# Attention block with a gated residual: contiguous HBM tiles for O, for the residual and for the output

## The chip, the cores and the metric

The kernel runs on one Trainium2 chip, on 8 cores at once. Each core computes one of the 8 batch elements on its own; nothing passes between cores. The metric is the device time in microseconds (us) of the slowest core.

## The reference, cut to what matters

```python
# x: (8, 2048, 4096); 32 query heads, 8 key/value heads, head size 128
xn = layernorm(x)
q, k, v = xn @ Wq.T, xn @ Wk.T, xn @ Wv.T          # rope on q and k
O = softmax(causal(q @ k.T / sqrt(128))) @ v       # per head, 4 query heads share one k, v
s = O.reshape(B, S, 4096) @ Wo.T
g = silu(top-2 mixture of 4 rank-16 adapters of xn)
out = x + s * g
```

## The kernel before, in words

A core holds its 2048 tokens in four chunks `c` of `TC` = 512 tokens, transposed, with features on partitions. There are three stages, written out by hand as numbered slots that each engine's program walks through.

1. Start. `pool_load_x` and `pool_load_w` bring x (bf16 after the cast in the transfer) into `xn[c]` and the first weights; the means, variances and router values are formed while the first projections run.
2. Attention. TensorE runs the projections (`pe_eighth`, line 384, 48 weight blocks of 128 columns by 4 chunks) mixed with scores (`pe_scores`, line 461) and with the products with V (`pe_values`, line 481). Work goes in "chunks" of one row block of 128 queries by up to 1024 keys. For each: VectorE takes the maximum (line 879), ScalarE the exponential into `pr` (line 594), VectorE scales `pr` (lines 861 to 866), the SP queue issues a DMA transpose from `pr` to `ptt` (`sp_transpose`, line 994), and TensorE uses `ptt` in `pe_values` eight chunks after the scores. There are six `pr` and six `ptt` buffers; the exponential of chunk s waits for the transpose of chunk s - 6. When a unit (one head by 512 tokens) is done, ScalarE copies it from PSUM to `ost` and SP stores it to the HBM tensor `OTs` (`sp_store_o`, line 1000), for 30 of the 32 heads, 120 stores of 128 KB. The last two heads go straight to `xn`. Meanwhile POOL loads the 48 weight blocks, 1 MB each in SBUF.
3. Output. `xn[c]` is overwritten by O: 20 loads of six heads each (`pool_load_o`, line 961), 5 for each chunk c, spread over the last slots of the attention stage and held back there by a wait on the count of scores. Then 128 output tiles (`TILES`: 32 feature blocks by 4 chunks) are computed: one matmul of the adapter part (`pe_delta`, line 495), a gate, 32 matmuls over the heads (`pe_output`, line 508), and on VectorE a product (line 900, into `outst`) and the sum with the residual `xs` (line 903). SP stores the tile (`sp_output`, line 1009) and loads the residual of the tile after the next (`sp_load_xs`, line 1004); there are two `xs` and two `outst` buffers. POOL loads one block of Wo, 1 MB in SBUF, for every four tiles. The first output tiles overlap the last heads of attention.

So the order of every transfer that the change touches is fixed: O stores, residual loads and output stores are in SP's program between the DMA transposes, O loads are in POOL's between the loads of Wo.

Of the kernel before, what the change touches and what calls it, by code (L numbers as in the profile page):

```python
# [9 lines left out]
F32 = mybir.dt.float32  # L10
BF16 = mybir.dt.bfloat16
# [4 lines left out]
S = 2048  # L16
H = 4096
NHB = H // 128
NQH = 32
NKV = 8  # L20
TC = 512
NC = S // TC
# [31 lines left out]
KEPT = 2  # L54
# [68 lines left out]
def scored_by(slot):  # L123
    return sum(len([s for s in ss if s < NCHK]) for x, ss in STEPS.items() if x <= slot)


O_PIECE = 6
O_LOADS = [(0, k, 748 + 2 * k) for k in range(5)] + [(1, 0, 758), ("W", 0, 0), (1, 1, 763), (1, 2, 765), (1, 3, 767),
           ("W", 1, 0), (1, 4, 771), ("W", 2, 0)]
O_LOADS += [(2, k, 775 + 2 * k) for k in range(5)] + [(3, k, 785 + 2 * k) for k in range(5)]  # L130

# [26 lines left out]
def build_nc():  # L158
    nc = bass.Bass("TRN2", target_bir_lowering=False, dynamic_dma_scratch_size=4096)
    st = ExitStack()  # L160

    xC = nc.dram_tensor("xC", [NC, 128, NHB * TC], F32, kind="ExternalInput")
    xT = nc.dram_tensor("xT", [H, S], F32, kind="ExternalInput")
    Wblk = nc.dram_tensor("Wblk", [NOB, 128, 4096], F32, kind="ExternalInput")
    Wo_blk = nc.dram_tensor("Wo_blk", [32, 128, 4096], F32, kind="ExternalInput")
    aw_in = nc.dram_tensor("aw_blk", [128, NHB * NR], F32, kind="ExternalInput")
# [1 line left out]
    cn_in = nc.dram_tensor("consts", [128, 256], F32, kind="ExternalInput")  # L168
    cf_in = nc.dram_tensor("cf32", [128, 32], F32, kind="ExternalInput")
    tg_in = nc.dram_tensor("trig", [128, 4096], F32, kind="ExternalInput")  # L170
    outT = nc.dram_tensor("outT", [H, S], F32, kind="ExternalOutput")
    OTs = nc.dram_tensor("OTs", [NC, 128, NQH * TC], BF16, kind="Internal")

    def sem(name):
        return st.enter_context(nc.semaphore(name))

    def sb(ctx, name, shape, dt):
        return ctx.enter_context(nc.sbuf_tensor(name, shape, dt))


    xn = [sb(st, f"xn{c}", [128, NHB * TC], BF16) for c in range(NC)]
# [11 lines left out]
    with ExitStack() as p1:  # L193
# [11 lines left out]
        with ExitStack() as p1b:  # L205
# [5 lines left out]
            ost = [sb(p1b, f"ost{i}", [128, TC], BF16) for i in range(2)]  # L211
# [32 lines left out]
    with ExitStack() as p3:  # L244
        wgx = sb(p3, "wgx", [128, 4096], BF16)
        sb(p3, "gap", [128, 3 * TC], BF16)
        xs = [sb(p3, f"xs{i}", [128, TC], F32) for i in range(2)]
        outst = [sb(p3, f"outst{i}", [128, TC], F32) for i in range(2)]
# [24 lines left out]
    d_ost = [sem(f"d_ost{i}") for i in range(2)]  # L273
    d_o = [sem(f"d_o{i}") for i in range(NC)]
    d_t = [sem(f"d_t{i}") for i in range(NPT)]
    d_xt = [sem(f"d_xt{i}") for i in range(2)]
    d_out = [sem(f"d_out{i}") for i in range(2)]
# [220 lines left out]
    def pe_output(t, k, q, x):  # L498
        nb, c = TILES[k]
        if q == 0 and x == 0:  # L500
            t.wait_ge(s_gate, k + 1)
            t.wait_ge(d_wo[nb % 3], 16 * (nb // 3 + 1))
            if k == FIRST_TILE[c]:
                t.wait_ge(d_o[c], 16 * (NQH - KEPT) // O_PIECE)
        for h in range(8 * q + 4 * x, 8 * q + 4 * x + 4):
# [431 lines left out]
    def pool_load_w(g, o):  # L937
        if o >= 3:
            g.wait_ge(s_proj, LAST_PU[o - 2] + 1)
        g.dma_start(weights(o)[:], bass.AP(Wblk, ob_block(OBS[o]) * 128 * 4096, [[4096, 128], [1, 4096]])).then_inc(  # L940
            d_wk if o == 0 else d_w[o % 2], 16)
# [10 lines left out]
    def pool_load_o(g, c, k, slot):  # L952

        if k == 0:
            n = STORED - NC + c + 1
            g.wait_ge(d_ost[0], 16 * ((n + 1) // 2))
            g.wait_ge(d_ost[1], 16 * (n // 2))
            g.wait_ge(s_proj, PU_OF[(("Q", NKV - 1, 3), c)] + 1)
        g.wait_ge(s_qk, scored_by(slot))
        n = O_PIECE * TC  # L960
        g.dma_start(xn[c][:, k * n:(k + 1) * n], bass.AP(OTs, c * 128 * NQH * TC + k * n, [[NQH * TC, 128], [1, n]])).then_inc(d_o[c], 16)

    def pool_program(g):
        g.dma_start(const_sb[:], cn_in.ap()).then_inc(d_const, 16)
        g.dma_start(aw[:], aw_in.ap()).then_inc(d_aw, 16)
        pool_load_x(g, 0, range(4))
        pool_load_w(g, 0)
        pool_load_x(g, 0, range(4, 8))
        pool_load_w(g, 1)
        pool_load_x(g, 1, range(8))  # L970
        g.dma_start(trig[:], tg_in.ap()).then_inc(d_trig, 16)
        pool_load_x(g, 2, range(8))
        pool_load_x(g, 3, range(8))
        pool_load_w(g, 2)
        g.memset(bcat[64:128, :], 0.0).then_inc(s_zero, 1)
        g.memset(mids[64:128, :], 0.0).then_inc(s_zero, 1)
        g.dma_start(bcat[0:64, :], bc_in.ap()).then_inc(d_bcat, 16)
        for o in range(3, NOB):
            pool_load_w(g, o)
        for c, k, slot in O_LOADS:  # L980
            if c == "W":
                pool_load_wo(g, k)
            else:
                pool_load_o(g, c, k, slot)
        for nb in range(3, 32):
            pool_load_wo(g, nb)
# [10 lines left out]
    def sp_store_o(y, u):  # L997
        h, j = UNITS[u]
        y.wait_ge(s_oev, u + 1)
        y.dma_start(bass.AP(OTs, j * 128 * NQH * TC + h * TC, [[NQH * TC, 128], [1, TC]]), ost[u % 2][:]).then_inc(d_ost[u % 2], 16)  # L1000

    def sp_load_xs(y, k):
        nb, c = TILES[k]
        y.dma_start(xs[k % 2][:], bass.AP(xT, nb * 128 * S + c * TC, [[S, 128], [1, TC]])).then_inc(d_xt[k % 2], 16)

    def sp_output(y, k):
        nb, c = TILES[k]
        y.wait_ge(s_out, k + 1)
        y.dma_start(bass.AP(outT, nb * 128 * S + c * TC, [[S, 128], [1, TC]]), outst[k % 2][:]).then_inc(d_out[k % 2], 16)
        if k + 2 < NT:  # L1010
            sp_load_xs(y, k + 2)

    def sp_program(y):
        y.dma_start(cf_sb[:], bass.AP(cf_in, 0, [[32, 128], [1, 8]])).then_inc(d_cf, 16)
        y.dma_start(tri[:], bass.AP(cf_in, 8, [[32, 128], [1, 16]])).then_inc(d_tri, 16)
        for sl in range(4 * START, END_SLOT + 2):
            for s in STEPS.get(sl, []):
                if 0 <= s - T_LAG < NCHK:
                    sp_transpose(y, s - T_LAG)
                u = UNIT_AT.get(s - PV_LAG - 1, 4 * NQH)  # L1020
                if u < STORED:
                    sp_store_o(y, u)
                    if u == 4 * (NQH - 3):
                        y.wait_ge(s_pv, 96 * 7)
                        sp_load_xs(y, 0)
                        sp_load_xs(y, 1)
            if sl - 1 in OUT_AT:
                sp_output(y, OUT_AT[sl - 1])
        y.wait_ge(d_out[0], 16 * NT // 2)
        y.wait_ge(d_out[1], 16 * NT // 2)  # L1030
# [66 lines left out]
```

## Time and profile before

| what | us |
|---|---|
| median of 3 runs (lowest, highest) | 2899.46 (2886.41, 3311.22) |
| time of the profiled execution | 2892.1 |
| its span, slowest core (core 4) | 2890.6 |
| spans of the eight cores | 2851.7 to 2890.6 |
| TensorE busy on core 4 | 2805.1 |

The span is the time between the first and the last instruction on a core. The profile page and the rows below are of core 4 unless their line says otherwise. The run of 3311.22 us is a disturbed one. A busy time of TensorE says only that matmuls were in flight.

### The profile page before, as it was taken

Reading aid. Unit: us, or ns where it says so; the run is one execution under the profiler, and the core shown is the slowest. Engines: PE = TensorE matmul, PEld = TensorE weight load, DVE = VectorE, ACT = ScalarE, POOL = GpSimd, SP = SyncE. Lnnn points to the kernel's source line nnn. Section 1 sums busy time; section 2 is a strip of 40 time slices with the busy share of each in tenths; the row PEclk is TensorE's granted clock in tenths of the full one; section 3 lists DMA queues with packets and bytes.
Section 4 is the critical chain, followed back from the end, with each engine's and each line's share of the span. In section 5 each row is a group of like instructions: output and inputs, shape, how many; then the busy total and the mean of one; then the engine's idle time right before and its main releaser. Section 6 shows DMA issues by size and latency. Waiting matters only on the chain.

```text
span 2890.6 us, 53593 instructions; the slowest of 8 cores (2851.7 to 2890.6 us)
## 1 busy us (share of the span) xinstructions
PE 2805.1 (97%) x16969; PEld 1451.6 (50%) x17296; DVE 1791.3 (62%) x4165; ACT 1024.1 (35%) x2266; POOL 79.5 (3%) x142
## 2 busy tenths in 40 slices
PE   6999999999999999999999999988999999999999
PEld 4645555555555555555555555544444444444444
DVE  2668888788888888888888888877112111112211
ACT  0024545455555555455555555555100000000000
POOL 3000000000000000000000000000000000000000
PEclk8879999999999999999999999999999999999999
DMA  9936666666666666767776666699645454444442
GB/s 157 152 52 108 113 115 121 112 118 116 121 116 116 115 114 116 119 118 118 120 117 118 118 121 112 132 226 214 131 112 114 107 119 105 118 102 117 103 119 71
DMA packets 655860, 347.63 MB, mean 120 GB/s; under 512 B 590112, under 2 KB 605600, under 8 KB 645152
## 3 DMA queue, kind: packets, MB, share of 16 engines
q1 hardware_dynamic: 636064, 225.58, 39.7%
q0 software_dynamic: 19520, 118.60, 23.6%
q8 instruction: 145, 2.38, 0.3%
q14 instruction: 131, 1.07, 0.1%
HBM read 255.03 MB, written 49.28 MB: 105 GB/s over the span
## 4 chain that ended last, share of the span: by engine, by line
PE 87%; DMA 5%; DVE 3%; issue 3%; ACT 2%; SPq 0%; POOL 0%; DVEq 0%; ACTq 0%; POOLq 0%
PE pp L384 41%; PE pp L508 29%; PE p_o L481 7%; PE ps L461 7%; DMA ptt<-pr 3%; DMA wg<-Wblk 1%; ACT pr L594 1%; DVE negm L879 1%; PE pp L495 1%; PE pg L346 1%; SPq L994 0%; PE prt L347 0%; DVE pr L866 0%; DVE ps L877 0%; DVE pr L864 0%
## 5 line engine op out<-in xcount | busy, mean ns | idle before, releaser
L384 PE MATMUL pp<-xn,wg 128*128 128x512 bf16 x5814 | 1412.6, 383 | 11.9 <-DVE qraw L677 2.3
L384 PEld LDWEIGHTS pp<-xn,wg 128*128 128x128 bf16 x6016 | 560.7, 99 | 547.6 <-issue 46.7
L879 DVE TENSOR_REDUCE negm<-ps 128x1 f32<-128x1024 f32 (+7 forms) x768 | 701.3, 913 | 113.2 <-PE ps L461 49.4
L508 PE MATMUL pp<-xn,wg 128*128 128x512 bf16 x2756 | 626.0, 380 | 5.6 <-DVE outst L900 1.8
L594 ACT ACTIVATE pr<-ps,negm 128x1024 bf16<-128x1024 f32 (+7 forms) x512 | 473.9, 926 | 405.3 <-DVE negm L879 343.3
L900 DVE TENSOR_TENSOR outst<-pp,ost 128x512 f32<-128x512 f32 x128 | 88.5, 691 | 675.2 <-PE pp L508 658.3
L508 PEld LDWEIGHTS pp<-xn,wg 128*128 128x128 bf16 x2816 | 275.1, 98 | 327.2 <-issue 3.4
L481 PE MATMUL p_o<-ptt,vt 128*128 128x128 bf16 x4352 | 370.0, 220 | 10.5 <-ACT xn L609 6.4
L481 PEld LDWEIGHTS p_o<-ptt,vt 128*128 128x128 bf16 x4352 | 302.0, 98 | 153.9 <-issue 15.6
L461 PE MATMUL ps<-kt,qring 128*128 128x512 bf16 (+3 forms) x1260 | 358.1, 348 | 17.0 <-ACT pr L594 15.1
L625 ACT ACTIVATE ost<-pp 128x512 bf16<-128x512 f32 x120 | 71.6, 597 | 770.5 <-PE pp L495 750.7
L594 ACT ACTIVATE pr<-ps,shift 128x128 bf16<-128x128 f32 (+7 forms) x256 | 189.5, 740 | 360.0 <-DVE shift L882 359.8
L508 PE MATMUL pp<-xn,wgx 128*128 128x512 bf16 x1254 | 284.2, 379 | 1.5
L461 PEld LDWEIGHTS ps<-kt,qring 128*128 128x128 bf16 x1280 | 124.1, 98 | 174.1 <-issue 32.8
L866 DVE TENSOR_SCALAR pr<-pr,rden 128x640 bf16<-128x640 bf16 (+7 forms) x512 | 187.8, 367 | 28.2 <-DVE rden L861 0.9
L508 PEld LDWEIGHTS pp<-xn,wgx 128*128 128x128 bf16 x1280 | 124.7, 98 | 148.2
L877 DVE TENSOR_TENSOR ps<-ps,const_sb 128x128 f32<-128x128 f32 x512 | 150.5, 294 | 23.7 <-PE ps L461 18.1
L864 DVE TENSOR_SCALAR pr<-pr,ea,rden 128x1024 bf16<-128x1024 bf16 x256 | 139.9, 546 | 28.2 <-DVE rden L861 0.8
L567 ACT ACTIVATE qraw<-pp 128x512 bf16<-128x512 f32 x128 | 76.0, 594 | 87.7 <-PE pp L384 71.5
L903 DVE TENSOR_TENSOR outst<-outst,xs 128x512 f32<-128x512 f32 x128 | 88.6, 692 | 26.8 <-DVE outst L900 22.6
L594 ACT ACTIVATION_READ_ACCUMULATOR pr<-ps,negm 128x1 f32 x512 | 100.2, 196 | 0.0
L940 POOL DMA_DIRECT2D wg<-Wblk x47 | 26.7, 567 | 1770.1 <-PE pp L384 1729.1
(93 smaller groups left out, 1223.8 us busy)
## 6 DMA issues: line engine op xcount, KB each, us to landing
wg<-Wblk POOLq DMA_DIRECT2D x47, 1024.0 KB, 9.2
xs<-xT SPq DMA_DIRECT2D x128, 256.0 KB, 4.3
outT<-outst SPq DMA_DIRECT2D x128, 256.0 KB, 3.5
wg<-Wo_blk POOLq DMA_DIRECT2D x22, 1024.0 KB, 9.9
xn<-xC POOLq DMA_DIRECT2D x32, 512.0 KB, 66.1
OTs<-ost SPq DMA_DIRECT2D x120, 128.0 KB, 2.8
xn<-OTs POOLq DMA_DIRECT2D x20, 768.0 KB, 6.2
ptt<-pr SPq DMA_TRANSPOSE x768, 3.2
```

Of the source, the lines that this page charges most:

```text
L384: mm = t.matmul(p_pr[p % 2][:], weights(o)[:, hb * 128:(hb + 1) * 128], xn[c][:, hb * TC:(hb + 1) * TC], start=(hb == 0), stop=(hb == NHB ...
L461: mm = t.matmul(p_s[PS_OF[s]][:, x:x + w], lhs, kt[g % 2][:, b * 1024 + x:b * 1024 + x + w], start=True, stop=True)
L481: mm = t.matmul(p_o[:, r * 128:(r + 1) * 128], vt[g % 2][:, 8 * b + k, :], ptt[s % NPT][:, k * 128:(k + 1) * 128], start=(b == 0 and k == ...
L508: mm = t.matmul(p_pr[k % 2][:], wo[nb % 3][:, h * 128:(h + 1) * 128], xn[c][:, h * TC:(h + 1) * TC], start=(h == 0), stop=(h == NQH - 1))
L567: a.activation(qraw[p % 2][:], p_pr[p % 2][:], AF.Copy, scale=ISD).then_inc(s_pev, 1)
L594: a.activation(pr[s % NP][:, 0:nb * 128], p_s[PS_OF[s]][:, 0:nb * 128], AF.Exp, bias=bias, accum_out=den[:, k:k + 1]).then_inc(s_exp, 1)
L864: v.tensor_scalar(pr[(s - 1) % NP][:], pr[(s - 1) % NP][:], ea[:, k:k + 1], rden[:, k:k + 1], ALU.mult, ALU.mult).then_inc(s_scale, 1)
L866: v.tensor_scalar(pr[s % NP][:, 0:nb * 128], pr[s % NP][:, 0:nb * 128], rden[:, k:k + 1], None, ALU.mult).then_inc(s_scale, 1)
L877: v.tensor_tensor(p_s[PS_OF[s]][:, n - 128:n], p_s[PS_OF[s]][:, n - 128:n], maskneg, ALU.add).then_inc(s_mask, 1)
L879: v.tensor_reduce(negm[:, k:k + 1], p_s[PS_OF[s]][:, 0:nb * 128], AX.X, ALU.max, negate=True).then_inc(s_max, 1)
L900: v.tensor_tensor(o[:], p_pr[k % 2][:], gt3[k % 2][:], ALU.mult).then_inc(s_mul, 1)
L903: v.tensor_tensor(o[:], o[:], xs[k % 2][:], ALU.add).then_inc(s_out, 1)
```

## The change: what it does

Three HBM layouts change; no instruction is added or taken away, and no wait or order is altered. Each DMA moves the same bytes to and from the same SBUF addresses.

- `OTs` was [chunk][partition][head x 512]: a partition's row is 32 KB, and a store of one head writes 128 runs of 1 KB, 32 KB apart; a load of six heads reads 128 runs of 6 KB, 32 KB apart. It becomes [chunk][piece of six heads][partition][6 x 512]: the runs are as long as before, but 6 KB apart for the store, and a load reads one contiguous region of 768 KB.
- `xT` (the residual) and `outT` (the output) were [4096, 2048] in f32: a tile of 128 by 512 was 128 runs of 2 KB, 8 KB apart. They become [32][4][128][512]: a tile is one contiguous region of 256 KB.
- The host lays the input out and puts the output back accordingly.

```diff
 O_PIECE = 6
+O_PIECES = (NQH - KEPT) // O_PIECE
@@
-    xT = nc.dram_tensor("xT", [H, S], F32, kind="ExternalInput")
+    xT = nc.dram_tensor("xT", [NHB, NC, 128, TC], F32, kind="ExternalInput")
@@
-    outT = nc.dram_tensor("outT", [H, S], F32, kind="ExternalOutput")
-    OTs = nc.dram_tensor("OTs", [NC, 128, NQH * TC], BF16, kind="Internal")
+    outT = nc.dram_tensor("outT", [NHB, NC, 128, TC], F32, kind="ExternalOutput")
+    OTs = nc.dram_tensor("OTs", [NC, O_PIECES, 128, O_PIECE * TC], BF16, kind="Internal")
@@ pool_load_o
         n = O_PIECE * TC
-        g.dma_start(xn[c][:, k * n:(k + 1) * n], bass.AP(OTs, c * 128 * NQH * TC + k * n, [[NQH * TC, 128], [1, n]])).then_inc(d_o[c], 16)
+        g.dma_start(xn[c][:, k * n:(k + 1) * n], bass.AP(OTs, (c * O_PIECES + k) * 128 * n, [[n, 128], [1, n]])).then_inc(d_o[c], 16)
@@ sp_store_o
-        y.dma_start(bass.AP(OTs, j * 128 * NQH * TC + h * TC, [[NQH * TC, 128], [1, TC]]), ost[u % 2][:]).then_inc(d_ost[u % 2], 16)
+        y.dma_start(bass.AP(OTs, ((j * O_PIECES + h // O_PIECE) * 128 * O_PIECE + h % O_PIECE) * TC,
+                            [[O_PIECE * TC, 128], [1, TC]]), ost[u % 2][:]).then_inc(d_ost[u % 2], 16)
@@ sp_load_xs
-        y.dma_start(xs[k % 2][:], bass.AP(xT, nb * 128 * S + c * TC, [[S, 128], [1, TC]])).then_inc(d_xt[k % 2], 16)
+        y.dma_start(xs[k % 2][:], bass.AP(xT, (nb * NC + c) * 128 * TC, [[TC, 128], [1, TC]])).then_inc(d_xt[k % 2], 16)
@@ sp_output
-        y.dma_start(bass.AP(outT, nb * 128 * S + c * TC, [[S, 128], [1, TC]]), outst[k % 2][:]).then_inc(d_out[k % 2], 16)
+        y.dma_start(bass.AP(outT, (nb * NC + c) * 128 * TC, [[TC, 128], [1, TC]]), outst[k % 2][:]).then_inc(d_out[k % 2], 16)
```

## Rows read from the trace of the kernel before

**Rows 1.** The page's head and engine list: busy time, share, instructions.

```profile
span 2890.6 us, 53593 instructions; the slowest of 8 cores (2851.7 to 2890.6 us)
PE 2805.1 (97%) x16969; PEld 1451.6 (50%) x17296; DVE 1791.3 (62%) x4165; ACT 1024.1 (35%) x2266; POOL 79.5 (3%) x142
```

**Rows 2.** Windows, core 4: PE, PEld, DVE, ACT, POOL busy; PEclk, DMA share, GB/s.

```profile
0.00:176.00 176.00, 144.97 (x1468) 95.66 (x1487) 78.73 (x162) 6.88 (x17) 26.70 (x46) 0.83 0.83 133
176.00:1860.00 1684.00, 1664.65 (x10685) 892.30 (x10896) 1416.42 (x3460) 856.78 (x1939) 24.93 (x44) 0.99 0.67 115
1860.00:2035.00 175.00, 148.51 (x958) 78.04 (x974) 130.10 (x304) 89.95 (x193) 12.57 (x23) 0.97 0.99 209
2035.00:2885.00 850.00, 845.84 (x3861) 385.33 (x3939) 164.63 (x238) 70.45 (x118) 15.31 (x29) 1.00 0.46 110
```

**Rows 3.** Waits, core 4, 1860 to 2040 us: total us, times, longest.

```profile
ACT pr L594 <- DMA ptt<-pr: 15.3, 5, 8.6
...
PE ps L461 <- ACT pr L594: 7.8, 8, 2.1
PE p_o L481 <- ACT xn L609: 6.4, 2, 5.0
PE pp L495 <- DVE outst L900: 6.0, 5, 1.9
...
PE p_o L481 <- DMA ptt<-pr: 2.6, 1, 2.6
```

**Rows 4.** The stretch 1860 to 2035 us on core 2, columns as above.

```profile
1860.00:2035.00 175.00, 130.69 (x809) 67.89 (x823) 105.56 (x245) 74.94 (x158) 11.09 (x20) 0.91 0.98 180
```

**Rows 5.** Windows of 5 us around TensorE's longest stall, core 4.

```profile
1945.00:1950.00 5.00, 0.44 (x3) 0.00 (x0) 1.22 (x1) 1.39 (x3) 0.53 (x1) 0.75 1.21 207
1950.00:1955.00 5.00, 4.35 (x19) 2.36 (x21) 2.06 (x6) 4.08 (x9) 0.00 (x0) 0.57 0.86 249
```

**Rows 6.** DMA queues (packets, MB, share) and issues, 1860 to 2035 us, core 4.

```profile
q1 hardware_dynamic: 53819, 17.47, 58.9%
q0 software_dynamic: 3312, 18.88, 39.7%
...
xn<-OTs POOLq DMA_DIRECT2D x20, 768.0 KB, 6.2
...
ptt<-pr SPq DMA_TRANSPOSE x65, 5.7
```

**Rows 7.** The same for 2035 to 2885 us.

```profile
q1 hardware_dynamic: 34262, 62.38, 23.0%
q0 software_dynamic: 4176, 30.41, 22.5%
...
outT<-outst SPq DMA_DIRECT2D x119, 256.0 KB, 3.4
xs<-xT SPq DMA_DIRECT2D x118, 256.0 KB, 4.3
wg<-Wo_blk POOLq DMA_DIRECT2D x20, 1024.0 KB, 9.9
```

**Rows 8.** DMA queue 1, 800 to 802 us: one O store and nothing else.

```profile
q1 hardware_dynamic: 144, 0.13, 19.5%
```

**Rows 9.** DMA rate in 40 slices of 2418 to 2423 us: one output store, one residual load.

```profile
GB/s 0 0 0 0 0 0 0 115 344 426 311 459 344 279 311 213 279 328 246 213 131 82 66 49 0 0 0 0 0 0 0 0 0 0 0 0 0 0 0 0
DMA packets 288, 0.52 MB, mean 105 GB/s; under 512 B 32, under 2 KB 32, under 8 KB 288
```

**Rows 10.** The page's list of queues, whole span, queue 0.

```profile
q0 software_dynamic: 19520, 118.60, 23.6%
```

**Rows 11.** Timeline, SP: one output store and the residual load behind it.

```profile
2403.87 0.33 SPq L1009 DMA_DIRECT2D outT<-outst  x1
2404.25 0.62 SPq L1004 DMA_DIRECT2D xs<-xT  x1
```

**Rows 12.** Timeline, VectorE and TensorE, of the same tile and the second after it.

```profile
2402.25 0.69 DVE L900 TENSOR_TENSOR outst<-pp,ost 128x512 f32<-128x512 f32 x1 [5.57 <-PE pp L508]
...
2416.49 0.69 DVE L900 TENSOR_TENSOR outst<-pp,ost 128x512 f32<-128x512 f32 x1 [5.57 <-PE pp L508]
2417.36 0.69 DVE L903 TENSOR_TENSOR outst<-outst,xs 128x512 f32<-128x512 f32 x1 [0.17 <-DVE outst L900]
...
2403.56 0.38 PE L495 MATMUL pp<-mids,bcat_sb 128*128 128x512 bf16 x1
```

More of the change, by code:

```diff
@@ L1088 @@
         xc = np.ascontiguousarray(xt.reshape(NHB, 128, NC, TC).transpose(2, 1, 0, 3).reshape(NC, 128, NHB * TC))
-        m = {"xT": xt, "xC": xc}
+        xr = np.ascontiguousarray(xt.reshape(NHB, 128, NC, TC).transpose(0, 2, 1, 3))
+        m = {"xT": xr, "xC": xc}
         m.update(shared)
@@ L1094 @@
     for i in range(8):
-        out[i] = res.results[i]["outT"].T
+        out[i] = res.results[i]["outT"].transpose(0, 2, 1, 3).reshape(H, S).T
     return out
```

## The prediction, made before the changed kernel was run

> **What bounds the kernel now.** I read the page's head first, then the busy times by stage, then the waits and the DMA queues of the one stage where TensorE is not full. TensorE is busy for 2805.1 us of 2890.6 [rows 1], so all its idle time together is 85.5 us, 3.0% of the span. By stage [rows 2] the idle time of core 4 is 31.0 us in the start (176 - 144.97), 19.4 us in the 1684 us of attention, 26.5 us in the 175 us in which the last heads overlap the first output tiles, and 4.2 us in the 850 us of output. The reader should see in the same rows the DMA share: 0.67 in attention, 0.46 in output, but 0.99 in the overlap. There the transfers are the limit, and there lies nearly all that a change of HBM layout can reach. The start stage's transfers (x, the first weights, the trig table) are not touched.
>
> How the full DMA engines stop TensorE is in the waits of the overlap [rows 3]: ScalarE's exponential waits 15.3 us in five places for a DMA transpose (its `pr` buffer is not free), TensorE waits 7.8 us for the exponential, 6.4 us for the copy of a kept head (itself late through V products that need `ptt`) and 2.6 us for a transpose directly. That is 16.8 us behind slow transposes; 6.0 us more is for VectorE's product of an output tile, which is late since VectorE is full in this stretch. A transpose lands there in 5.7 us by the median [rows 6]. Core 2 has 44.3 us idle in the same stretch [rows 4], so this stage is where the cores differ most. A long stall costs something after it as well: in the 5 us in which TensorE did 0.44 us of work the granted clock was 0.75, and 0.57 in the 5 us behind it [rows 5], that is, some of that stretch ran at the 1.2 GHz level and not at 2.4.
>
> **The change part by part.** Nothing is added or moved, and no queue gets another instruction. What can change is the DMA engines' time for the same bytes. So the question is whether the strided transfers now take longer than contiguous ones. The trace has contiguous ones beside them: every weight block is one contiguous region in HBM.
>
> - *Weight block, contiguous.* In the output stage queue 0 holds only 29 of them (20 rows shown and 9 into the third buffer; 30.41 MB in SBUF) and takes 22.5% of 850 us [rows 7]: 191.3 us of all 16 engines, 6.59 us each. It reads 2.10 MB of f32, so it reads at 318 GB/s.
> - *Residual and output tiles, 2 KB runs 8 KB apart.* Queue 1 in the same window holds 237 of them, 62.38 MB, at 23.0% [rows 7]: 195.5 us, 0.825 us each for 262144 bytes, 318 GB/s. That is the weight block's rate; the stride costs nothing that can be seen.
> - *O loads, 6 KB runs 32 KB apart.* In the overlap queue 0 takes 39.7% of 175 us, 69.5 us, for 20 O loads and 3 weight blocks (18.88 MB) [rows 6]. Less 3 x 6.59 us for the weights, 49.7 us are left, 2.49 us for each 786432 bytes, 316 GB/s. Again the same rate, though here with the transposes on the engines.
> - *O stores, 1 KB runs 32 KB apart.* One of them alone took 19.5% of 2 us, 0.39 us for 131072 bytes, 336 GB/s [rows 8].
>
> The count of packets should stay as well. The whole of queue 0's 19520 packets [rows 10] is 135 transfers of 144 packets and one of 80 (the table with 64 rows), that is, one packet for each partition's row and 16 more, and that holds for the contiguous weight blocks and the strided x and O alike. The pair of output store and residual load has 288, twice 144 [rows 9]. A contiguous region on SP's queue is the one case that the trace does not show; if its rows were joined, 128 packets per tile would become fewer, which can only shorten 0.825 us.
>
> So I take zero for each of the four, as the values nearest to them (318 against 316, 318 and 336) say. The bounds: the highest rate in any slice of the isolated pair is 459 GB/s [rows 9]. If the touched transfers all ran so in the overlap, 20 O loads would take 34.3 us and not 49.7, the 18 residual and output tiles there 10.3 and not 14.9, the 4 O stores 1.1 and not 1.6: 20.5 us less of 175. The transposes would take the room, and at most the 16.8 us of core 4's waits would go (on core 2, with more idle, some 20). The other side has the same size: were the contiguous form as much slower, 20 us of transfer would be added in a stretch that is full, and TensorE would wait for them, +20 us. For small losses there is no cover here; the cover of the overlap is already used up.
>
> In attention the 116 stores take 45 us of the DMA engines' 1128 us (0.67 x 1684), 4%; a change of a third in them is hidden below the 19.4 us that are idle at all, under 0.3 us. In the output stage the transfers lie beside the matmuls: an output store issued at 2403.87 us [rows 11] must have landed when the product of the second tile after it starts at 2416.49 [rows 12], 12.6 us later, and lands in 3.4 by the median [rows 7]; a residual load issued at 2404.25 is needed at 2417.36, 13.1 us later, and lands in 4.3. So a faster transfer gains nothing there, and even twice the time costs nothing. The very last store is on the path: it is issued about 2.6 us before the end, of which its bytes are 0.8 us; 0 to 0.3 us either way.
>
> The sum is the profiled execution's own time, 2892.1 us (its span 2890.6 and 1.5 around it), plus zero: 2892 us. The median of the runs shown is 2899.5 and the lowest 2886.4, so 2892 lies between them, and three undisturbed executions spread over 13 us.
>
> [...]
>
> **The rivals.**
>
> *First: the overlap gets shorter.* The strided rows slow the engines down in a way that the shares hide (a share counts the time of packets, and the contiguous weight block may be held back by its cast). Then O loads and tiles near 459 GB/s take the 17 to 20 us out of the overlap: 2892 - 18 = 2874 us. For it speaks that this stage is full and TensorE idle there; against it the equal rates.
>
> *Second: the overlap gets longer.* A contiguous tile touches 256 KB of HBM at once and not 128 places in 1 MB; were that region served by fewer parts of the memory, the transfers would be slower, and the transposes with them: +18, 2910 us. For it: no contiguous write stands in this trace. Against it: the weight blocks read at 318 GB/s.
>
> *Third, the slow side: the output store becomes the bound.* Its place is the loop of store, landing, product (line 900) and sum (line 903) over two `outst` buffers. The product at 2402.25 ends at 2402.94, and TensorE's next matmul into that PSUM bank comes at 2403.56 [rows 12], so 0.6 us may be lost before TensorE waits: the point is a landing of 12.6 + 0.6 = 13.2 us. Behind it each further microsecond costs one per two tiles, 60 us over 120 tiles. A landing of 14.2 us at every tile would give 2952 us, slower by 2%. That is four times the 3.4 us measured, so I give it little.
>
> *Fourth: the layout is not what changes the transfers,* since rows are joined on SP's queue and the tiles go out in fewer, larger packets. That cuts packet time of the tiles alone, 4.6 us in the overlap at most: 2888 us.
>
> **How the numbers follow.** Forecast (no difference, 2880 to 2903 with the spread of the executions): 0.68, the fourth rival's 0.04 falling in the same span. First rival: 0.14. Second: 0.11. Third: 0.03. The range: 2868 to 2912 takes in the forecast and the first two rivals for the most part, with the bounds of -20 and +20 us around 2892; about 0.1 is left out, the third rival among it. A difference of 2% is 58 us, about what a measurement of this kernel can tell from no change. Faster by that would need more than two thirds of all idle time, of which 31 us is in the untouched start: 0.02. Slower by 2%: the third rival and a little of the second with the clock falling behind longer stalls: 0.04. The rest, 0.94, is within 2%.
>
> **What would show it.** In the changed profile: TensorE's busy time near 2805; in the overlap a DMA share still near 1.0, O loads at about 2.5 us of engine time, transposes landing in 5 to 6 us and 20 to 45 us of idle time by core; in the output stage queue 1 at about 23%, landings of 3 to 5 us and no wait of TensorE; packets of queue 0 and 1 unchanged at 19520 and about 636,000. The forecast is wrong if the share of queue 1 in the output stage or of queue 0 in the overlap moves by more than a tenth, or if the idle time of the overlap moves on all cores the same way by more than 10 us.

## The result, and the profile after

| | before | after |
|---|---|---|
| median of 13 runs each, us | 2897.3 | 2887.6 |
| lowest, us | 2885.1 | 2876.5 |
| profiled execution, us (span) | 2892.1 (2890.6) | 2884.7 (2883.1) |
| spans of the cores in it, us | 2851.7 to 2890.6 | 2847.3 to 2883.1 |

The ratio of the times is 0.9967, with a 95% interval of 0.9951 to 0.9983: 9.6 us (5 to 14) less. Some executions of either kernel have the cores of one die at a lower clock and take up to 540 us longer; the ratio and the means leave them out, the medians above do not.

The changed kernel's page, of its slowest core (core 2): span, engines, DMA packets and queues.

```profile
span 2883.1 us, 53920 instructions; the slowest of 8 cores (2847.3 to 2883.1 us)
...
PE 2798.5 (97%) x17296; PEld 1441.5 (50%) x17296; DVE 1790.3 (62%) x4165; ACT 1023.9 (36%) x2266; POOL 79.4 (3%) x142
...
DMA packets 655860, 347.63 MB, mean 121 GB/s; under 512 B 590112, under 2 KB 605600, under 8 KB 645152
...
q0 software_dynamic: 19520, 118.60, 23.3%
```

Not one packet more or less: queue 0 has the 19520 of [rows 10], and the total, 655860, is that of the kernel before. The stages of core 2 (busy times, granted clock, DMA share, GB/s), to hold against [rows 2] and [rows 4]:

```profile
0.00:176.00 176.00, 146.59 (x1557) 95.74 (x1558) 89.43 (x201) 10.65 (x28) 26.70 (x46) 0.95 0.82 134
176.00:1860.00 1684.00, 1673.68 (x10975) 894.34 (x10974) 1426.09 (x3476) 867.03 (x1959) 26.55 (x47) 1.00 0.68 118
1860.00:2035.00 175.00, 134.28 (x859) 69.06 (x858) 110.19 (x252) 76.32 (x162) 10.86 (x20) 0.93 1.01 188
2035.00:2877.00 842.00, 842.00 (x3903) 381.68 (x3901) 163.20 (x236) 69.85 (x117) 15.32 (x29) 1.00 0.43 110
```

Core 2 still idles 40.7 us in the overlap (44.3 in [rows 4]), while core 1, in the same execution, idles 15:

```profile
1860.00:2035.00 175.00, 160.04 (x979) 80.77 (x978) 110.05 (x250) 76.93 (x161) 11.96 (x22) 1.00 0.95 212
```

One core of one execution can't show 10 us here, so I measured each stage by its milestones on all cores. The line of the transposes gives the first and the last start, that of the O loads the first; core 2 and then core 1:

```profile
L995 SPq DMA_TRANSPOSE ptt<-pr x768: 1120/1232/19532, 171.2 to 2016.6; - x192
...
L962 POOL DMA_DIRECT2D xn<-OTs x20: 527/527/710, 1847.4 to 2005.8; - x20
```

```profile
L995 SPq DMA_TRANSPOSE ptt<-pr x768: 1103/1217/5887, 171.0 to 1980.7; - x192
...
L962 POOL DMA_DIRECT2D xn<-OTs x20: 527/527/777, 1840.6 to 1969.9; - x20
```

"The overlap" below is the time from the first O load to the last transpose: 169.2 us on core 2 and 140.1 on core 1. The mean over the eight cores, before and after: first transpose 175.2 and 171.3 us (cores 4 and 5 of the profile before started 15 us late, at a granted clock of 0.83); from there to the first O load 1676.4 and 1673.1; overlap 161.1 and 155.6; from there to the last output store 864.5 and 864.1. The output stage does not move, although its transfers landed sooner in this trace. The output stage of core 2 (queue 1 and issues, against [rows 7]; before, this core had 22.0%, and landings of 3.3 and 4.4):

```profile
q1 hardware_dynamic: 34000, 61.89, 21.6%
...
outT<-outst SPq DMA_DIRECT2D x118, 256.0 KB, 2.9
xs<-xT SPq DMA_DIRECT2D x117, 256.0 KB, 3.6
```

By the mean over the cores an output store lands in 2.5 us in this stage (3.3 before), a residual load in 3.7 (4.3).

### The profile page after: what moved, and what is told of

Its sections match the earlier page's. It is cut to its first block, busy times and chain, and to the rows that moved or that the text cites. A ratio compares the mean times of both kernels' runs of the same rounds, so it can differ in the third digit from the quotient of the medians.

```text
span 2883.1 us, 53920 instructions; the slowest of 8 cores (2847.3 to 2883.1 us)
## 1 busy us (share of the span) xinstructions
PE 2798.5 (97%) x17296; PEld 1441.5 (50%) x17296; DVE 1790.3 (62%) x4165; ACT 1023.9 (36%) x2266; POOL 79.4 (3%) x142
## 2 busy tenths in 40 slices
DMA packets 655860, 347.63 MB, mean 121 GB/s; under 512 B 590112, under 2 KB 605600, under 8 KB 645152
## 3 DMA queue, kind: packets, MB, share of 16 engines
q0 software_dynamic: 19520, 118.60, 23.3%
## 4 chain that ended last, share of the span: by engine, by line
PE 87%; DMA 6%; DVE 3%; issue 2%; ACT 1%; SPq 0%; POOL 0%; DVEq 0%; ACTq 0%; POOLq 0%
PE pp L385 41%; PE pp L509 29%; PE p_o L482 7%; PE ps L462 7%; DMA ptt<-pr 4%; DMA wg<-Wblk 1%; PE pp L496 1%; ACT pr L595 1%; DVE negm L880 1%; PE pg L347 1%; PE prt L348 0%; SPq L995 0%; DVE pr L865 0%; DVE pr L867 0%; DVE ps L878 0%
## 5 line engine op out<-in xcount | busy, mean ns | idle before, releaser
L385 PE MATMUL pp<-xn,wg 128*128 128x512 bf16 x6016 | 1433.8, 380 | 2.0 <-DVE qraw L678 2.0
L509 PE MATMUL pp<-xn,wg 128*128 128x512 bf16 x2816 | 629.5, 379 | 0.3 <-DVE ost L890 0.3
L867 DVE TENSOR_SCALAR pr<-pr,rden 128x640 bf16<-128x640 bf16 (+7 forms) x512 | 187.8, 367 | 28.2 <-DVE rden L862 0.9
L865 DVE TENSOR_SCALAR pr<-pr,ea,rden 128x1024 bf16<-128x1024 bf16 x256 | 139.8, 546 | 28.2 <-DVE rden L862 0.8
L941 POOL DMA_DIRECT2D wg<-Wblk x47 | 26.6, 565 | 1745.7 <-PE pp L385 1703.4
```

Source lines behind the costliest of these rows:

```text
L385: mm = t.matmul(p_pr[p % 2][:], weights(o)[:, hb * 128:(hb + 1) * 128], xn[c][:, hb * TC:(hb + 1) * TC], start=(hb == 0), stop=(hb == NHB ...
L509: mm = t.matmul(p_pr[k % 2][:], wo[nb % 3][:, h * 128:(h + 1) * 128], xn[c][:, h * TC:(h + 1) * TC], start=(h == 0), stop=(h == NQH - 1))
L865: v.tensor_scalar(pr[(s - 1) % NP][:], pr[(s - 1) % NP][:], ea[:, k:k + 1], rden[:, k:k + 1], ALU.mult, ALU.mult).then_inc(s_scale, 1)
L867: v.tensor_scalar(pr[s % NP][:, 0:nb * 128], pr[s % NP][:, 0:nb * 128], rden[:, k:k + 1], None, ALU.mult).then_inc(s_scale, 1)
```

## The experiments

The slowest core's time scatters by some 5 to 9 us from run to run, so beside it stands the mean span: the mean of the eight cores' spans, averaged over the executions that the ratio counts. It is steadier. The error given is the standard error of the difference from the kernel before, run on the same chip; a difference of less than two errors is not told from zero. The kernels ran in three groups, each on a chip of its own: O alone, both tiles and all; the three kernels with part of the tiles and the kernel before; and the last four of the table.

| kernel | ratio of times (95% interval) | mean span less that of before, us | overlap in its trace, us |
|---|---|---|---|
| before again | | | 168.4 |
| O alone | 0.9992 (0.9960 to 1.0024) | -1.7 +- 1.9 | 161.0 |
| both tiles | 0.9970 (0.9937 to 1.0002) | -8.3 +- 1.8 | 153.0 |
| all (the changed kernel again) | 0.9962 (0.9939 to 0.9985) | -7.9 +- 1.7 | 153.3 |
| first 12 tiles | 0.9992 (0.9964 to 1.0020) | -5.9 +- 1.4 | 156.9 |
| the other 116 tiles | 0.9992 (0.9966 to 1.0018) | -3.7 +- 1.5 | 160.0 |
| output tiles alone | 1.0029 (1.0005 to 1.0052) | +0.8 +- 1.5 | 166.8 |
| residual tiles alone | 0.9975 (0.9952 to 0.9998) | -4.4 +- 1.1 | 156.9 |
| all, and x of the start | 0.9986 (0.9964 to 1.0008) | -5.8 +- 1.5 | 149.1 |
| all, O rows 512 KB apart | 0.9998 (0.9971 to 1.0026) | +0.6 +- 2.4 | 166.5 |
| all, without O loads | 0.9886 (0.9854 to 0.9917) | -20.1 +- 0.7 | 143 |

In the traces the other stages stay put: 1672.7 to 1675.5 us for attention and 863.8 to 864.4 for output in all traces of this table that have O loads, so the overlap is what differs. (Without O loads its start is set at 1845 us.)

**O's layout alone.** The diff of the changed kernel without the lines for `xT` and `outT`.

```diff
-    OTs = nc.dram_tensor("OTs", [NC, 128, NQH * TC], BF16, kind="Internal")
+    OTs = nc.dram_tensor("OTs", [NC, O_PIECES, 128, O_PIECE * TC], BF16, kind="Internal")
(and the addresses of sp_store_o and pool_load_o)
```

> Only O's layout is changed; residual and output tiles stay strided. The whole change gave a ratio of 0.9967, and its trace has output stores landing in 2.3 to 2.9 us (3.2 to 3.7 before) and O loads unchanged at 6 to 7 us. Theory A (the tiles' transfers became cheaper and relieve the full DMA engines in the overlap): no gain here, ratio 0.999 to 1.001, output stores still 3.2 to 3.7 us. Theory B (O's loads and stores became cheaper): the whole gain, ratio 0.996 to 0.998. Theory C (the difference is one of placement in HBM or of chance): ratio anywhere within 0.996 to 1.004, with nothing that follows the edit.

-1.7 +- 1.9 us: no gain that can be told from none. Theory B falls. (Its landings were, over the whole span, 3.2 and 3.9, which is shorter than in my first trace of before, 3.5 and 4.3; the kernel before on another chip had 3.2 and 4.0. Landings differ by chip, so I compare them on one chip only: in the output stage 3.1 and 3.8 us here, 2.5 and 3.8 with both tiles contiguous. In place, then, the store lands sooner as a tile; for the load no difference is to be seen there.)

**The tiles alone.** The other half.

```diff
-    xT = nc.dram_tensor("xT", [H, S], F32, kind="ExternalInput")
+    xT = nc.dram_tensor("xT", [NHB, NC, 128, TC], F32, kind="ExternalInput")
-    outT = nc.dram_tensor("outT", [H, S], F32, kind="ExternalOutput")
+    outT = nc.dram_tensor("outT", [NHB, NC, 128, TC], F32, kind="ExternalOutput")
(and the addresses of sp_load_xs and sp_output)
```

> Only residual and output tiles are contiguous; O goes through rows of 32 KB as before. Theory A: the whole gain, ratio 0.996 to 0.998, output stores landing in 2.3 to 2.9 us, queue 1 at 22 to 23% of the output stage (22 to 29% before). Theory B: ratio 0.999 to 1.001 although the landings are shorter, since they are hidden in the output stage. Theory C: no order.

The whole gain: -8.3 +- 1.8 us, 6.6 +- 2.2 below O alone, though the ratio of the slowest cores, 0.9970, has an interval that just reaches 1. Theory A holds so far.

**The changed kernel again.**

> The changed kernel itself on the same chip and beside the same runs of the kernel before. Theories A and B: ratio 0.995 to 0.998 again, mean span over the cores about 12 us shorter. Theory C: the ratio may lie at 1.000.

0.9962 in new runs, beside new runs of the kernel before: the gain is there again, and theory C falls. The mean span fell by 7.9 +- 1.7 us and not by the 12 that I expected.

**The transfers by themselves.** A kernel with no computation: on all 8 cores, 20 transfers of each kind in turn, each after the one before has landed, and then bursts of eight.

```python
for k in range(REP):
    y.dma_start(strided(outT, k), src[:]).then_inc(d, 16)
    y.wait_ge(d, n)
    y.dma_start(tile(outT, 40 + k), src[:]).then_inc(d, 16)
    y.wait_ge(d, n)
    y.dma_start(xs[0][:], strided(xT, k)).then_inc(d, 16)
    ...
```

> Leaves out the whole computation: each kind of transfer runs alone, one after the other and in bursts of eight, strided and contiguous in turn, on all 8 cores. Theory A: the contiguous output store lands at least 0.5 us sooner than the strided one (2 KB runs 8 KB apart), the residual load 0.3 us or more sooner. Theory B: the same for the O load (768 KB) or O store. My blind estimate (all at one rate): no kind differs by over 0.1 us, and bursts of eight tiles take 6.6 us plus a landing either way.

For core 4, the issue row of each kind and the time to landing, in this order: output store strided, as a tile; residual load strided, as a tile.

```profile
L63 SPq DMA_DIRECT2D outT<-src x20: 337/338/373, 97.2 to 374.7; - x20
DMA to landing us min/median/max: 2.4/2.5/3.0
...
L66 SPq DMA_DIRECT2D outT<-src x20: 337/338/343, 99.8 to 377.3; - x20
DMA to landing us min/median/max: 2.0/2.0/2.5
...
L69 SPq DMA_DIRECT2D xs<-xT x20: 339/340/343, 101.9 to 379.3; - x20
DMA to landing us min/median/max: 3.0/3.4/4.2
...
L72 SPq DMA_DIRECT2D xs<-xT x20: 333/340/340, 105.5 to 382.8; - x20
DMA to landing us min/median/max: 2.5/2.7/2.8
```

The landings of the O store, rows 32 KB and 6 KB apart, and of the O load, rows 32 KB apart and contiguous:

```profile
DMA to landing us min/median/max: 1.7/1.7/1.8
...
DMA to landing us min/median/max: 1.7/1.7/2.0
...
DMA to landing us min/median/max: 4.3/4.5/4.8
...
DMA to landing us min/median/max: 4.3/4.5/5.0
```

The tile saves 0.5 us per store and 0.7 per load, on the other cores 0.4 to 0.7 and 0.4 to 0.9; O's transfers are the same to 0.1 us either way, but for the O store of core 7 (1.7 and, with rows 6 KB apart, 2.0). Theory A has its condition, and my blind estimate (no kind differs by over 0.1 us) is wrong for the tiles and right for O. The share of queue 1 while one load is on its way, strided (3.52 us long) and as a tile (2.74 us):

```profile
q1 hardware_dynamic: 144, 0.26, 36.4%
```

```profile
q1 hardware_dynamic: 144, 0.26, 41.1%
```

That is 1.28 and 1.13 us of engine time: 0.15 us less, but the load lands 0.7 us sooner. For the stores it is 26.6% of 2.6 and 32.7% of 2.1 us, 0.69 both times. Some 35 single transfers of each kind, over all cores, give by the mean 1.12 and 0.94 us for the load and 0.74 and 0.70 for the store. So for a transfer alone most of what the stride costs is not in the busy share.

In bursts of eight, one behind the other, it is. Core 4, one burst of output stores, strided (8.20 us long) and as tiles (6.89 us):

```profile
q1 hardware_dynamic: 1152, 2.10, 83.1%
```

```profile
q1 hardware_dynamic: 1152, 2.10, 81.6%
```

That is 6.8 and 5.6 us of engine time. Over 32 bursts on eight cores a burst of stores takes 9.0 us strided (8.2 to 10.7) and 7.3 as tiles (6.9 to 8.3), with 0.89 and 0.70 us of engine time for each store; a burst of loads takes 10.8 (9.2 to 12.6) and 9.7 (8.2 to 11.5), with 0.96 and 0.88 for each load. Where the queue is kept full, the tile thus saves 0.18 us of engine time per store and 0.09 per load. For the 8 stores and 10 loads in the overlap that is 2.3 us in all, an estimate from these bursts, and the gain is 8 us: that the tiles are cheaper is shown, the size of what they bring is not accounted for by it.

**First tiles, and later tiles.** Same tensors, with a tile's address chosen by its block; the host follows.

```diff
+def as_tile(nb):
+    return nb < 3          # the complement: nb >= 3
+    def tile_at(t, nb, c):
+        if as_tile(nb):
+            return bass.AP(t, (nb * NC + c) * 128 * TC, [[TC, 128], [1, TC]])
+        return bass.AP(t, nb * 128 * S + c * TC, [[S, 128], [1, TC]])
```

> Only the first 12 output tiles (feature blocks 0 to 2, nearly all of those that lie in the overlap) are contiguous, residual and output; the other 116 tiles and O stay as before. Theory A says that the tiles' cheaper transfers act through the full DMA engines of the overlap: the whole gain, mean span over the cores 7 to 9 us below the kernel before, ratio 0.996 to 0.998. Rival D says that it acts in the 850 us of output, by all tiles: under a tenth of the gain, mean span within 1 us of before.

> The complement: the first 12 tiles strided, the other 116 contiguous, O as before. Theory A: no gain, mean span within 2 us of before. Rival D: 7 to 9 us less. If the gain came through less traffic in HBM as a whole, for instance through the other core of a pair that is already or still in another stage, this kernel would have a part of it too, since cores of a pair run within some 30 us of each other.

-5.9 +- 1.4 and -3.7 +- 1.5 us. Twelve tiles of 128 bring at least as much as the other 116 (the difference, 2.2 +- 1.5 us, is within two errors), which speaks for the overlap; rival D, the output stage by all tiles, falls also by its unchanged 864 us. But the later tiles bring something, which theory A alone did not allow. That cores reach the stages some 30 us apart and one core's output loads meet another's overlap in HBM would fit; it was not tested by itself. The ratios (both 0.9992) don't tell either from no change.

**Output tiles alone.**

> Only the output tensor is tiled; residual and O as before. Alone, a contiguous output store landed 0.5 us sooner, a contiguous residual load 0.7 us sooner. If the gain goes by the transfers' own time, the stores bring 0.4 of it: mean span 3 us (2 to 5) below before, output stores landing in about 2.5 us in the output stage. If it were the residual loads alone: nothing.

The stores landed in 2.6 us in the output stage, nearly as foretold, and it brought nothing: +0.8 +- 1.5, the ratio even 1.0029. The part of theory A that gave the stores 0.4 of the gain is wrong. Why is open: in bursts the tile saves a store more engine time than a load (0.18 us against 0.09).

**The kernel before again**, for a trace.

> The kernel before, for a trace from the same chip as the others. Theory A: overlap (first O load to last transpose) some 5 to 10 us longer by the mean of the cores than in the changed kernel, output stage the same 864 us.

Overlap 168.4 us, with one core at 199.8 (163.9 without it); 15 us above the changed kernel's 153.3, more than foretold. Its first trace had 161.1, so a mean of eight cores in one execution scatters by some 5 us; the four traces with a strided residual have 161 to 168, the five with a contiguous one 149 to 157.

**Residual tiles alone.**

> Only the residual tensor is tiled; output and O as before. So far: both tiles changed gave a mean span 8.3 us below before, the output alone +0.8 (nothing), O alone -1.7 (nothing beyond its error). Theory A2 (it is the residual loads' time in the full DMA engines of the overlap): the whole 8 us, mean span 2871 to 2873 where before has 2880, overlap 152 to 158 us (168 before). Rival E (the two tile changes only work together, since either alone leaves the engines full): at most 3 us less.

-4.4 +- 1.1 us, ratio 0.9975 (0.9952 to 0.9998): four errors from zero, half of the -8.3 +- 1.8 that both tiles brought on another chip, and above rival E's 3 us, though by little more than the error. On this chip the kernel with everything contiguous, x of the start too (below), brought -5.8 +- 1.5, 1.4 +- 1.6 more. So the residual loads are a cause; whether the output stores add something when the loads are contiguous too, neither difference settles.

**The waits of the overlap, on all cores.** The chain that [rows 3] shows for one core can be summed over eight. On core 7 with O alone contiguous, and then with both tiles contiguous, on the same chip, 1840 to 2050 us (total us, times, longest):

```profile
ACT pr L595 <- DMA ptt<-pr: 40.5, 12, 9.0
PE ps L462 <- ACT pr L595: 17.2, 11, 3.5
PE p_o L482 <- ACT xn L610: 6.8, 2, 5.4
```

```profile
ACT pr L595 <- DMA ptt<-pr: 21.1, 5, 8.9
PE ps L462 <- ACT pr L595: 12.0, 9, 5.5
PE p_o L482 <- ACT xn L610: 6.7, 2, 5.3
```

By the mean over the cores ScalarE waits 28 to 39 us for transposes in the four traces with a strided residual and 17 to 25 in the five with a contiguous one. TensorE's waits behind it (these two and the one for a transpose itself) are 24 to 30 us and 15 to 20, by the mean 27.0 and 18.4. Its wait for VectorE's product is 7.6 to 8.0 us in all nine. On the chip where O alone and both tiles ran TensorE's waits behind the transposes are 24.1 us with O alone against 18.6 and 18.3 with the tiles contiguous, for overlaps of 161.0 against 153.0 and 153.3. So of the 10.7 us by which the overlaps of the two kinds differ (164.3 and 153.6 by the mean), 8.6 are TensorE's waiting behind the transposes.

**x of the start in pieces, too.**

```diff
-    xC = nc.dram_tensor("xC", [NC, 128, NHB * TC], F32, kind="ExternalInput")
+    xC = nc.dram_tensor("xC", [NC, 8, 128, 4 * TC], F32, kind="ExternalInput")
-  bass.AP(xC, c * 128 * NHB * TC + 4 * q * TC, [[NHB * TC, 128], [1, 4 * TC]])
+  bass.AP(xC, (c * 8 + q) * 128 * 4 * TC, [[4 * TC, 128], [1, 4 * TC]])
```

> The changed kernel, and x for the start stage in contiguous pieces too (32 loads of 1 MB f32, 8 KB runs, 64 KB apart before). If contiguity helps every read that fills the DMA engines, the first transposes start earlier than at 171 to 175 us, by 1 to 4 us, and the mean span falls as much below the changed kernel. If only runs of 2 KB or less gain (the 6 KB runs of O did not), the start stays and the time is that of the changed kernel, ratio to before 0.996 to 0.998.

The first transpose starts at 171.8 us, the same as with the residual alone on the same chip (171.8). Making runs of 8 KB, 64 KB apart, contiguous gains nothing there. As a version it is the changed kernel's equal within the errors.

**O's rows 512 KB apart.**

```diff
-    OTs = nc.dram_tensor("OTs", [NC, O_PIECES, 128, O_PIECE * TC], BF16, kind="Internal")
+    OTs = nc.dram_tensor("OTs", [NC, 128, 262144], BF16, kind="Internal")
(and the addresses with that pitch)
```

> The changed kernel, but the rows of O in HBM lie 512 KB apart (32 KB before, 6 KB after). [...] If the pitch matters as little as from 6 to 32 KB, the time is that of the changed kernel. It tells if O's layout could matter here at all.

Queue 0 and the O loads on core 0 between 1845 and 2010 us, with this pitch:

```profile
q0 software_dynamic: 3024, 17.30, 50.1%
...
xn<-OTs POOLq DMA_DIRECT2D x18, 768.0 KB, 7.0
```

and in the changed kernel (its second trace):

```profile
q0 software_dynamic: 3254, 18.62, 43.3%
...
xn<-OTs POOLq DMA_DIRECT2D x20, 768.0 KB, 6.0
```

Reckoned as in the prediction (the weight blocks at 6.59 us off), an O load takes 3.5 us of engine time on this core and not 2.7. But core 0 is the highest of eight here: they go from 2.4 to 3.5, with a mean of 2.95, where the two traces of the changed kernel have 2.7 and 2.6 and the two of the kernel before 2.8 and 3.0. So the pitch of 512 KB makes an O load about a tenth longer, if anything. The mean span is +0.6 +- 2.4 us and the overlap 166.5, as if the gain of the tiles were lost; against the kernel of the last experiment, the nearest on this chip, it is 6.4 +- 2.7 us. O's layout can probably matter at such a pitch; between 32 and 6 KB no run shows that it does.

**Without the O loads.** The wait for them is gone with them, so the output product reads what is in the buffers. No trace that has O loads shows TensorE waiting for one in the overlap, so the wait by itself was worth nothing there.

```diff
-                pool_load_o(g, c, k, slot)
+                pass
-            if k == FIRST_TILE[c]:
-                t.wait_ge(d_o[c], 16 * (NQH - KEPT) // O_PIECE)
```

> The changed kernel without the 20 O loads: the output product uses what is in the buffers, so it leaves out the reading back of O. It measures what the O loads' 50 us of engine time cost in the overlap. If the full DMA engines set its length, the overlap falls from 155 us to the 135 to 142 us that TensorE's own work takes, and the cores differ by less than 5 us. If it is the transposes alone that fill the engines, it stays above 150.

Its slowest core (3), 1845 to 1985 us: queues, transposes, and the window's row.

```profile
q1 hardware_dynamic: 43264, 13.08, 56.7%
q0 software_dynamic: 432, 3.15, 15.5%
...
ptt<-pr SPq DMA_TRANSPOSE x54, 3.2
```

```profile
1845.00:1985.00 140.00, 113.45 (x739) 58.78 (x738) 108.54 (x254) 73.83 (x160) 1.59 (x3) 0.96 0.73 117
```

and core 2 of the kernel before, in its second trace, same stretch:

```profile
q0 software_dynamic: 2912, 16.71, 54.1%
q1 hardware_dynamic: 37335, 11.26, 53.4%
...
ptt<-pr SPq DMA_TRANSPOSE x50, 7.4
```

```profile
1845.00:1985.00 140.00, 110.94 (x707) 56.71 (x705) 103.71 (x246) 70.65 (x153) 11.02 (x20) 0.94 1.08 201
```

With the engines at 0.7 and not above 1.0, a transpose lands in 3.2 us as in the rest of attention, the overlap falls to 143 us by the mean (135 to 142 expected), the mean span by 20 us and the slowest core's time by 31 (ratio 0.9886). The cores still differ by 11 us, not under 5. TensorE's waits behind the transposes fall to 9.6 us by the mean, from the 27.0 of the strided residual. This is what full DMA engines cost: the change wins back a third of it.

## Why the prediction was right, and where it was not

The forecast was 2892 us and no difference within 2%; 2887.6 lies in the range, but the real change is -0.33%, clear of zero, where I had summed to zero. That 2887.6 is only 4 us from 2892 is in part luck: the sum started from one execution at 2892.1, 5 us below the median of the kernel before, 2897.3, and that makes up for half of the gain that it left out.

- *Where the time can move.* Right. I read the overlap as the only stage where a transfer can cost time; attention kept its length within 4 us and output within 1 us in every trace with O loads, and taking the O loads away moved the time by relieving just that stretch. Only the 3.7 +- 1.5 us of the later tiles don't fit in it.
- *"So I take zero for each of the four."* This is the step that failed, for one of the four surely: the residual load, which by itself lands 0.7 us sooner as a tile and gave -4.4 +- 1.1 us when nothing else was changed. The output store lands 0.5 us sooner, took 0.18 us less engine time in bursts, and alone gave nothing. O loads and stores were rightly at zero (4.5 against 4.5, 1.7 against 1.7 us).
- *Why the rows misled me.* I had 318 GB/s for the tiles and 318 for the contiguous weight block and called the stride free. First, that was core 4: on the eight cores of that profile queue 1's share in the output stage, 2035 to 2885 us, went from 22.0 to 28.6%, mean 24.4. It is 21.9 in the changed kernel, but this does not go with the form either, since O alone, with strided tiles, had 22.0 on the chip where both tiles had 22.1. Nor was 2.49 us for an O load typical: the eight cores of that trace have 2.3 to 3.3 (1845 to 2010 us), mean 2.8, or 283 GB/s in place of 316. Second, the mean of load and store hid the load. Third, a tile by itself, as the output stage has them, shows little of its stride in the engines' busy time (0.15 us of 1.28 in the load shown, while its landing changed by 0.7); in bursts it showed. Equal throughput of unlike transfers says nothing on stride; the same transfer in both forms would have.
- *The signs named beforehand* came nearly all: a DMA share of 1.01 in the overlap, idle times there of 15 to 43 us by core, the same packets, queue 1's share down from 24.4 to 21.9%, just about the tenth that I had set as the limit. They held with a gain of 10 us as they would have without one. The mean idle time of the overlap moved from 31.9 to 28.2 us, far below the 10 us that I had set as a sign.
- *The bounds.* The gain of 9.6 us lies within the 20 us that I gave as the end of that side. The first rival (the overlap gets shorter, 2874) had the place right and the size at double; its price took O loads to 459 GB/s, and these did not change. The second rival (a contiguous tile is slower) and the third (the store becomes the bound) did not come: landings fell and the output stage ran without a wait. The fourth is refuted by the equal packet counts.
- *The last store.* As said: issued at 2880.8 us on core 2, 2.3 before the end.
- *Hidden in the output stage.* Right: landings shorter by 0.8 us per store and 0.6 per load in the two traces of the result, in 120 tiles, moved its 864 us by nothing.
- *The Trainium skill,* DMA: Bandwidth & Descriptors, section Latency and other measured facts, gives copies of 16 KiB rows at 207 GB/s where the rows lie 512 KiB apart in HBM and at 103 GB/s where they lie 4 MiB apart, with 214 as the full rate, and advises to pad the pitch or to lay tiles out contiguously. The run with O's 6 KB rows at 512 KB agrees that the loss at that pitch is small (2.95 us of engine time against 2.6 and 2.7); no run here has a pitch of 4 MiB. That a contiguous tile also helps 2 KB rows at 8 KB, runs of this case show: 9.0 us against 7.3 for a burst of stores.

Shown: the gain comes with the tiles and is not shown for O, the residual loads by themselves bring a good part of it, it lies in the overlap, and there TensorE waits less behind the transposes (18.4 us and not 27.0 by the mean). Argued only: that the loads do this by taking the DMA engines for a shorter time. The landing of transposes in the overlap, 1845 to 1985 us, fell from 6.2 to 6.5 us (before, O alone, output alone) to 6.0 to 6.2 (the kernels with a contiguous residual), which is the right way but small, and the 2.3 us of engine time saved are a quarter of the gain. Not settled: the part of the later tiles, and whether the stores add to the loads.

## What to carry to other kernels

Look for the stretch in which the DMA share reaches 1.0 and TensorE idles; a transfer's form matters there first, here 10 of 2890 us, though nine tenths of the touched transfers lie elsewhere. To price a layout, compare the same transfer in both forms, by its landing when alone and by the engines' busy time in bursts, on all cores and not on one, and where the effect is a few tenths of a per cent take the mean over cores instead of the slowest one.

## What the runs showed that I had not expected

One event goes with a long overlap. On core 2 of the changed kernel the waits in it are these (total us, times, longest):

```profile
ACT pr L595 <- DMA ptt<-pr: 40.6, 8, 22.0
...
PE p_o L482 <- ACT xn L610: 19.8, 2, 18.4
```

POOL issues an O load and, with no wait between, the third block of Wo, and then an O load again; SP's row is of the transposes in the same stretch:

```profile
1918.54 0.53 POOL L962 DMA_DIRECT2D xn<-OTs  x1 [8.26 <-PE ps L462]
1919.06 0.55 POOL L951 DMA_DIRECT2D wgx<-Wo_blk  x1
1930.02 0.54 POOL L962 DMA_DIRECT2D xn<-OTs  x1 [10.41 <-PE ps L462]
```

```profile
1899.59 46.58 SPq L995 DMA_TRANSPOSE ptt<-pr  x12
```

```profile
wgx<-Wo_blk POOLq DMA_DIRECT2D x1, 1024.0 KB, 25.1
```

The Wo block lands after 25.1 us and not after 10, and TensorE stands still (windows of 5 us; the last three figures are granted clock, DMA share and GB/s):

```profile
1930.00:1935.00 5.00, 0.00 (x0) 0.00 (x0) 0.81 (x1) 0.00 (x0) 0.54 (x1) 0.88 1.13 93
1935.00:1940.00 5.00, 0.00 (x0) 0.00 (x0) 0.00 (x0) 0.00 (x0) 0.00 (x0) 0.50 1.22 111
1940.00:1945.00 5.00, 0.00 (x0) 0.00 (x0) 0.00 (x0) 0.00 (x0) 0.00 (x0) 0.50 1.10 66
```

The engines are busy all through and move 66 to 111 GB/s, about half of the overlap's mean of 188, and the clock is granted at its 1.2 GHz level. Over the 96 cores of twelve traces, this block took over 18 us on 34, whose overlap is 166.4 us by the mean, and less on 62, with 155.0. It came on 14 of the 32 cores with a strided residual (before twice, O alone, output alone) and on 11 of the 40 with a contiguous one (the changed kernel twice, both tiles, residual alone, x of the start too), so the change may act in part by making it rarer; these counts are too small to show it, and it is the smaller part. Among the cores with the event the overlap is 170.4 us by the mean with a strided residual and 161.6 with a contiguous one, among those without it 159.6 and 150.6: 9 us less either way, of 10.7 in all. Why some cores have it I can't say. To issue that block at another slot is the next thing to try for the 20 to 30 us that the full engines cost; it was not run.
